# Getting the passage between two stages ready during the first stage's last rows: scan loads behind their own stores, rows of weights, clears and a function table

## The chip, the cores and the metric

The kernel runs on one core of a Trainium2 chip. The core has five engines with instruction queues of their own: TensorE (PE; its weight loads are shown as PEld), VectorE (DVE), ScalarE (ACT), GpSimd (POOL) and SyncE (SP, which here only issues DMAs). They meet through semaphores. Sixteen DMA engines move data between HBM and the on-chip memory (SBUF). The metric is the device time of one execution in microseconds, as the median over runs.

## The reference

Two layers on an input `x` of 32 x 56 x 56 x 256 (fp32), cut to what matters:

```
h = relu(x)
h = depthwise_conv3x3(h, dw_kernel, dilation 2, SAME) + dw_bias
h = h @ pw_kernel + pw_bias                     # 256 -> 256, per pixel
g = h * inv + (beta - moving_mean * inv)        # inv = gamma / sqrt(moving_var + eps)

for point p on the spiral from the centre outwards: # 3136 points, in order
    neigh = mean of g at the 4 neighbours of p  # those inside the image
    y = tanh([g[p], neigh] @ w1 + b1) @ w2 + b2 # a number per image
    g[p] = g[p] + y * w_y                       # later points see this value
```

The second layer is a scan: a point needs the new values of those neighbours that come before it on the spiral.

## The kernel before

**Stage one** makes for every pixel its value after the first layer (256 numbers) and the scan's hidden sums before any update (512 numbers). It goes over 112 image rows (16 images a half, two halves, 56 rows each), seven tiles of 128 pixels a row, 784 tiles in all, software-pipelined by a hand-written `tick` loop that every engine runs through in step. TensorE turns input rows and makes the products (L863 to L871); DVE and ACT do the depthwise convolution, the sums of neighbours and the split of fp32 into a high and a low part (`u_hi`, `u_lo`, three slots used in turn). ACT copies the two results of tile n into `ex[:, n % 4]` (L506, L508) and refills the bank for a later tile with the bias (L556). POOL then scatters the 768 numbers of each of the 128 pixels into `s_px` in HBM, in the order in which the scan wants them (L453, an indirect DMA, counted by `stored[n % 4]`).

**Stage two**, the scan, works on tiles of 128 = 4 rings x 32 images. The spiral's 28 rings run at once, staggered, in seven groups of four rings; a level is one step of all live groups, and 897 tiles in all are done level by level, with seven groups alive for 32 levels, then six, and so on to one. For tile `c`: SP loads its rows of `s_px` into slot `c % 14` of `px_t` with two DMAs (L432); TensorE puts the hidden sums into a PSUM bank (`hand_over(c)`, L883, four tiles ahead) and adds the effect of updated neighbours (`add_sums(c)`, L894); ACT takes the tanh (L565); DVE makes the dot product with `w2` (`dot`, L736) and the new value (`finish`, L744, which sets `out_ready` and so frees the slot for tile c + 14); POOL scatters it to the output (L465).

**The passage.** Most of the scan's tables lie in memory that stage one has used: `px_t` in `dw_rows`, `hist`, `columns` and `shift_sb` in `near`, `v_sel` and `s_rows` in `u_hi`. So each engine waits at the end of stage one before it gets them ready: SP for all 784 scatters and for DVE's clear of `px_t` (`pre_clear`), POOL to the end of its tick loop for its clears (`cleared`), ACT for the last product to make `v_sel` (four copies of `v_rows`, each scaled by a column, L561), DVE for the last product to make `s_rows` (L721, L723). TensorE waits for all results to be copied and for `s_ready`, `v_ready`, `tabs_in` and `cleared`, and only then hands over tiles 0 to 3.

```python
            for i in range(OUT1_SLOTS):                                    # SP, L424
                sp.wait_ge(stored[i], 16 * (TILES1 // OUT1_SLOTS))
            sp.wait_ge(pre_clear, 1)
            for c in range(TILES):
...
            pe.wait_ge(hid_copied, TILES1)                                 # TensorE, L876
            pe.wait_ge(xp_copied, TILES1)
...
            pe.wait_ge(cleared, 1)
            for c in range(AHEAD):
                hand_over(c)
```

Of the kernel before, what the change touches and what calls it, by code (L numbers as in the profile page):

```python
# [8 lines left out]
P = 128  # L9
# [17 lines left out]
OUT1_SLOTS = 4  # L27
PART_TILES = (4, 3)
XP_BANKS = 2

# [47 lines left out]
def ring_of(g, q):  # L78
    return RINGS - Q + 1 - Q * g + q
# [136 lines left out]


TABLES = ("store_row", "wave_row", "coef", "wrap", "sel", "shift")

# [31 lines left out]
def build(nc, x, dwk, dwb, pwk, pwb, gamma, beta, mmean, mvar, w1, b1, w2, b2, wy,  # L251
# [7 lines left out]
    with ctx:  # L259
# [62 lines left out]

        in_uhi = Region(u_hi[:, :, :, :].rearrange("p a b c -> p (a b c)"), U_SLOTS * 2 * CK * HID)
        v_sel = in_uhi.take(V_ROWS * HID).rearrange("p (k n) -> p k n", k=V_ROWS)
        s_rows = in_uhi.take(2 * P).rearrange("p (k n) -> p k n", k=2)

# [73 lines left out]
        def _(sp):  # L400
# [22 lines left out]

            for i in range(OUT1_SLOTS):  # L424
                sp.wait_ge(stored[i], 16 * (TILES1 // OUT1_SLOTS))
            sp.wait_ge(pre_clear, 1)
            for c in range(TILES):
                q0, q1 = held(c)
                if c >= PX_SLOTS:
                    sp.wait_ge(out_ready, c - PX_SLOTS + 1)  # L430
                for h in range(HALVES):
                    sp.dma_start(px_t[HP * h + NB * q0:HP * h + NB * q1, c % PX_SLOTS, :],  # L432
                                 s_px[h][c * HP + NB * q0:c * HP + NB * q1, :]).then_inc(px_in[c % PX_SLOTS], 16)

        @block.gpsimd
        def _(pool):
# [10 lines left out]

            for tick in range(FIRST_TICK, LAST_TICK + 1):
                n = tick - ROW_AT - TILE_LAG - 2
                if 0 <= n < TILES1:  # L450
# [5 lines left out]

            pool.wait_ge(lo_ready, 4 * ROWS)
            pool.memset(hist, 0.0)
            for part in range(2):
                last = pool.memset(columns[part], 0.0)  # L460
            last.then_inc(cleared, 1)
            pool.wait_ge(rows_in, 48)
# [9 lines left out]
        def _(act):  # L472
# [13 lines left out]
            for tick in range(FIRST_TICK, LAST_TICK + 1):  # L486
# [10 lines left out]
                if tick == FILL_TICK:  # L497
                    act.wait_ge(setup_v, SETUP_V)
                    for n in range(XP_BANKS):
                        act.activation(xp_bank(n), bias_all[:, :], ACT.Copy).then_inc(xp_filled, 1)  # L500
                n = tick - ROW_AT - TILE_LAG - 1
                if 0 <= n < TILES1:
# [55 lines left out]

            act.wait_ge(xp_ready, TILES1)
            for i in range(V_ROWS):  # L560
                last = act.activation(v_sel[:, i, :], v_rows[:, :], ACT.Copy, scale=sel_sb[:, i:i + 1])  # L561
            last.then_inc(v_ready, 1)
            for c in range(TILES):
# [14 lines left out]
        def _(dve):  # L578
# [139 lines left out]
            dve.memset(pre_t, 0.0).then_inc(pre_clear, 1)  # L718
            dve.wait_ge(xp_ready, TILES1)

# [77 lines left out]
        def _(pe):  # L798
# [76 lines left out]

            pe.wait_ge(hid_copied, TILES1)  # L876
            pe.wait_ge(xp_copied, TILES1)

            def hand_over(c):
                pe.wait_ge(px_in[c % PX_SLOTS], 16 * HALVES * (c // PX_SLOTS + 1))  # L880
                if c >= BANKS:
                    pe.wait_ge(y_ready, c - BANKS + 1)
                pe.matmul(psum[:, c % BANKS, :], ident[:, :], pre_t[:, c % PX_SLOTS, :], start=True,  # L883
                          stop=False)
# [21 lines left out]
            def idle_products(n, part):  # L906


                for _ in range(n):
                    pe.matmul(psum[:, BANKS + part, :], v_sel[:, 0, 0:P], v_sel[:, 0, :], start=True, stop=True)  # L910

            pe.wait_ge(s_ready, 1)
            pe.wait_ge(v_ready, 1)
            pe.wait_ge(tabs_in, 48)
            pe.wait_ge(cleared, 1)
            for c in range(AHEAD):
                hand_over(c)
            for c in range(TILES):
# [76 lines left out]
```

## Time and profile before

| | |
|---|---|
| time, median of 3 runs | 4501.12 us (4487.58 to 4502.08) |
| the profiled execution | 4502.8 us, span 4501.0 us |
| mean granted TensorE clock | 0.99 of full speed |
| busy share of the span | PE 96%, PEld 74%, DVE 88%, ACT 58%, POOL 47% |
| moved through HBM | 835.5 MB, 186 GB/s over the span |
| stage one ends, scan begins | at about 2991 and 3004 us |

The span runs from the first to the last instruction. Times in rows are microseconds from its start, unless marked ns. Busy shares are averages over two stages that have different limits, and a TensorE counted as busy need not be at its peak, since matmuls are pipelined and their ends are modelled. The granted clock is what the chip gives TensorE: 1.00 is 2.4 GHz, 0.50 is 1.2 GHz.

### The profile page before, as it was taken

Reading aid. Unit: us, or ns where it says so; the run is one execution under the profiler, and the core shown is the slowest. Engines: PE = TensorE matmul, PEld = TensorE weight load, DVE = VectorE, ACT = ScalarE, POOL = GpSimd, SP = SyncE. Lnnn points to the kernel's source line nnn. Section 1 sums busy time; section 2 is a strip of 40 time slices with the busy share of each in tenths; the row PEclk is TensorE's granted clock in tenths of the full one; section 3 lists DMA queues with packets and bytes.
Section 4 is the critical chain, followed back from the end, with each engine's and each line's share of the span. In section 5 each row is a group of like instructions: output and inputs, shape, how many; then the busy total and the mean of one; then the engine's idle time right before and its main releaser. Section 6 shows DMA issues by size and latency. Waiting matters only on the chain. (4 is left out here: it accounts for less than half of the span.)

```text
span 4501.0 us, 62820 instructions
## 1 busy us (share of the span) xinstructions
PE 4313.7 (96%) x21177; PEld 3334.6 (74%) x21177; DVE 3970.0 (88%) x5682; ACT 2614.1 (58%) x4523; POOL 2103.3 (47%) x1694
## 2 busy tenths in 40 slices
PE   3999999999999999999999999989999999999889
PEld 2888888888888888888888888864455555555566
DVE  7999999999998899999999999738899989998874
ACT  3666666666666666666666666544444444444551
POOL 0644434444444334333433443436676766765542
PEclk6999999999999999999999999999999999999999
DMA  4444444444444444444444443459999999998751
GB/s 98 138 144 144 142 146 143 140 148 138 142 147 141 141 149 139 144 144 142 144 144 139 149 139 134 160 187 331 336 347 350 331 312 298 307 286 245 212 167 37
DMA packets 257007, 835.52 MB, mean 186 GB/s; under 512 B 64304, under 2 KB 65584, under 8 KB 256560
## 3 DMA queue, kind: packets, MB, share of 16 engines
q1 hardware_dynamic: 148656, 417.52, 33.0%
q0 software_dynamic: 105776, 411.21, 24.7%
q8 instruction: 172, 2.82, 0.3%
q10 hardware_dynamic: 2256, 2.77, 0.2%
q14 instruction: 147, 1.20, 0.1%
HBM read 420.17 MB, written 425.85 MB: 188 GB/s over the span
## 5 line engine op out<-in xcount | busy, mean ns | idle before, releaser
L453 POOL DMA_INDIRECT s_px<-ex,wave_idx x784 | 1186.7, 1514 | 1804.1 <-ACT ex L508 1753.6
L662 DVE SCALAR_TENSOR_TENSOR dw_rows<-relu_rows,taps,dw_rows 128x1792 f32<-128x1792 f32 x872 | 1800.1, 2075 | 6.0 <-ACT relu_rows L547 5.0
L863 PE MATMUL psum<-w_hi,u_hi 128*128 128x512 f32 x3136 | 1256.0, 401 | 35.0 <-DVE u_lo L712 33.5
L864 PE MATMUL psum<-w_lo,u_hi 128*128 128x512 f32 x3136 | 1227.5, 391 | 0.0
L865 PE MATMUL psum<-w_hi,u_lo 128*128 128x512 f32 x3136 | 1223.7, 390 | 0.0
L465 POOL DMA_INDIRECT out<-x_tok x897 | 912.7, 1018 | 588.3 <-DVE x_tok L744 386.2
L506 ACT ACTIVATE ex<-psum 128x512 f32<-128x512 f32 x784 | 468.7, 598 | 903.3 <-PE psum L865 899.6
L883 PE MATMUL psum<-dw_rows,ident 128*128 128x512 f32 x1666 | 880.1, 610 | 44.3 <-DMA dw_rows<-s_px 28.9
L736 DVE CUSTOM_DVE_ANT_0 psum<-psum,x_tok,b_col 128x512 f32<-128x512 f32 x897 | 677.0, 755 | 154.6 <-ACT psum L565 153.9
L565 ACT ACTIVATE psum<-psum 128x512 f32<-128x512 f32 x897 | 522.0, 582 | 488.8 <-PE psum L894 485.7
L863 PEld LDWEIGHTS psum<-w_hi,u_hi 128*128 128x128 f32 x3136 | 591.4, 189 | 135.7 <-DVE u_lo L712 33.7
L865 PEld LDWEIGHTS psum<-w_hi,u_lo 128*128 128x128 f32 x3136 | 589.2, 188 | 131.8
L864 PEld LDWEIGHTS psum<-w_lo,u_hi 128*128 128x128 f32 x3136 | 592.4, 189 | 95.7
L894 PE MATMUL psum<-u_hi 128*128 128x512 f32 x897 | 619.5, 691 | 43.6 <-ACT u_hi L574 42.8
L883 PEld LDWEIGHTS psum<-dw_rows,ident 128*128 128x128 f32 x1666 | 275.4, 189 | 263.1 <-DMA dw_rows<-s_px 126.7
L744 DVE SCALAR_TENSOR_TENSOR x_tok<-x_tok,near,dw_rows 128x256 f32<-128x256 f32 x897 | 433.0, 483 | 26.5 <-DMA out<-x_tok 22.1
L870 PE MATMUL psum<-pw_lo,u_hi 128*128 128x256 f32 x1568 | 443.4, 283 | 0.0
L871 PE MATMUL psum<-pw_hi,u_lo 128*128 128x256 f32 x1568 | 443.4, 283 | 0.0
L869 PE MATMUL psum<-pw_hi,u_hi 128*128 128x256 f32 x1568 | 439.5, 280 | 0.0
L712 DVE TENSOR_TENSOR u_lo<-near,u_hi 128x1024 fp32r<-128x1024 f32 x224 | 243.7, 1088 | 209.9 <-ACT u_hi L526 209.9
L547 ACT ACTIVATE relu_rows<-psum 128x896 f32<-128x896 f32 x224 | 413.2, 1848 | 21.5 <-DMA dwb_c<-L_conv_dw_bias 10.7
L508 ACT ACTIVATE ex<-psum 128x256 f32<-128x256 f32 x784 | 301.0, 384 | 70.7
(95 smaller groups left out, 4828.4 us busy)
## 6 DMA issues: line engine op xcount, KB each, us to landing
dw_rows<-s_px SPq DMA_DIRECT2D x1230, 192.0 KB
x_tok<-x SPq DMA_DIRECT2D x112, 896.0 KB, 6.9
dw_rows<-s_px SPq DMA_DIRECT2D x338, 144.0 KB
out<-x_tok POOLq DMA_INDIRECT x897
s_px<-ex,wave_idx POOLq DMA_INDIRECT x784, 3.9
dw_rows<-s_px SPq DMA_DIRECT2D x112, 96.0 KB
dw_rows<-s_px SPq DMA_DIRECT2D x114, 48.0 KB
relu_rows<-coef SPq DMA_DIRECT2D x1, 5212.0 KB, 18.4
```

The source lines that it names most:

```text
L453: pool.indirect_dma_start(s_px[n // (H * T)], bass.IndirectOffsetOnAxis(wave_idx[:, n:n + 1], 0), ex[:, n % OUT1_SLOTS, :], None, bounds_c ...
L465: pool.indirect_dma_start(out_rows, bass.IndirectOffsetOnAxis(store_idx[:, c:c + 1], 0), o_t[:, c % OUT_SLOTS, :], None, bounds_check=OUT_ ...
L506: act.activation(ex[:, n % OUT1_SLOTS, 0:HID], psum[:, 4 + n % 2, :], ACT.Copy).then_inc(hid_copied, 1)
L565: act.activation(psum[:, c % BANKS, :], psum[:, c % BANKS, :], ACT.Tanh).then_inc(th_ready, 1)
L662: dve.scalar_tensor_tensor(out=dst, in0=pair_rows(relu_rows, k + ky - 1, c, 2 * kx * NB), scalar=taps[:, c, 3 * ky + kx:3 * ky + kx + 1], ...
L736: dve.tensor_tensor_reduce(out=bank, in0=bank, in1=w2_row, scale=1.0, scalar=b2_col[:, 0:1], op0=ALU.mult, op1=ALU.add, accum_out=y_of(c)) ...
L863: pe.matmul(hid, hi, w_hi[:, k, :], start=k == 0, stop=False)
L864: pe.matmul(hid, hi, w_lo[:, k, :], start=False, stop=False)
L865: last = pe.matmul(hid, lo, w_hi[:, k, :], start=False, stop=k == 2 * CK - 1)
L870: pe.matmul(point, hi, pw_lo[:, k, :], start=False, stop=False, skip_group_check=True)
L883: pe.matmul(psum[:, c % BANKS, :], ident[:, :], pre_t[:, c % PX_SLOTS, :], start=True, stop=False)
L894: pe.matmul(psum[:, c % BANKS, :], s_rows[:, part, :], v_sel[:, row, :], start=False, stop=True, skip_group_check=by_act(c)).then_inc(pre_ ...
```

## The change

Six edits, all around the passage:

1. SP no longer waits for all scatters before the first scan load. A new function `last_stores()` works out for each scan tile the last scatter that writes any of its rows; in the load loop SP waits for that many scatters whenever the number grows. The wait for `pre_clear` stays ahead of the loop.
2. `v_sel` and `s_rows` move to the one slot of `u_hi` and `u_lo` that the last image row doesn't use (`FREE_SLOT`, slot 2), so they can be written once tile 776 is through.
3. ACT makes `v_sel` inside its tick loop, ahead of the copies of tile 782, and runs a one-column Tanh behind it, which brings the function's table with it.
4. DVE makes `s_rows` after tile 776 instead of after tile 783.
5. POOL does its clears inside its tick loop, ahead of the scatter of tile 777.
6. TensorE hands over tiles 0 to 3 ahead of its waits for the tables; the wait for the last copies splits: the one for `hid_copied` stands ahead of the hand-over of tile 4, the one for `xp_copied` ahead of the first `add_sums`.

```diff
+FREE_SLOT = (2 * ROWS - 3) % U_SLOTS
...
+def last_stores():
+    last = [0] * TILES
+    at_group = {ring_of(g, q): (g, q) for g in range(GROUPS + 1) for q in range(Q)}
+    for r in range(RINGS + 1):
+        for i in range(max(1, 8 * r)):
+            p = ring_point(r, i)
+            if p is not None:
+                c = TILE_AT[i, at_group[r][0]]
+                last[c] = max(last[c], ((HALVES - 1) * H + p[0]) * T + p[1] // WI)
+    return last
...
-        v_sel = in_uhi.take(V_ROWS * HID).rearrange("p (k n) -> p k n", k=V_ROWS)
-        s_rows = in_uhi.take(2 * P).rearrange("p (k n) -> p k n", k=2)
+        v_sel = u_hi[:, FREE_SLOT, :, :]
+        s_rows = u_lo[:, FREE_SLOT, 0, 0:2 * P].rearrange("p (k n) -> p k n", k=2)
...
-            for i in range(OUT1_SLOTS):
-                sp.wait_ge(stored[i], 16 * (TILES1 // OUT1_SLOTS))
             sp.wait_ge(pre_clear, 1)
+            through = 0
+            last = last_stores()
             for c in range(TILES):
+                if last[c] >= through:
+                    through = last[c] + 1
+                    for i in range(OUT1_SLOTS):
+                        sp.wait_ge(stored[i], 16 * len(range(i, through, OUT1_SLOTS)))
...
             for tick in range(FIRST_TICK, LAST_TICK + 1):                  # POOL
+                if tick == LAST_TICK - T:
+                    pool.wait_ge(lo_ready, 4 * ROWS)
+                    pool.memset(hist, 0.0)
+                    for part in range(2):
+                        last = pool.memset(columns[part], 0.0)
+                    last.then_inc(cleared, 1)
...                                                                        # (taken out behind the loop)
+                if tick == LAST_TICK - 3:                                  # ACT
+                    act.wait_ge(xp_ready, TILES1 - T)
+                    for i in range(V_ROWS):
+                        last = act.activation(v_sel[:, i, :], v_rows[:, :], ACT.Copy, scale=sel_sb[:, i:i + 1])
+                    last.then_inc(v_ready, 1)
+                    act.wait_ge(conv_step, CONV_BEFORE[PAIRS])
+                    act.activation(taps[:, 0, 0:1], taps[:, 0, 0:1], ACT.Tanh)
...                                                                        # (taken out behind the loop)
             dve.memset(pre_t, 0.0).then_inc(pre_clear, 1)                  # DVE
-            dve.wait_ge(xp_ready, TILES1)
+            dve.wait_ge(xp_ready, TILES1 - T)
...
-            pe.wait_ge(hid_copied, TILES1)                                 # TensorE
-            pe.wait_ge(xp_copied, TILES1)
             def hand_over(c):
+                if c == 4:
+                    pe.wait_ge(hid_copied, TILES1)
                 pe.wait_ge(px_in[c % PX_SLOTS], 16 * HALVES * (c // PX_SLOTS + 1))
...
+            for c in range(AHEAD):
+                hand_over(c)
             pe.wait_ge(s_ready, 1)
             pe.wait_ge(v_ready, 1)
             pe.wait_ge(tabs_in, 48)
             pe.wait_ge(cleared, 1)
-            for c in range(AHEAD):
-                hand_over(c)
+            pe.wait_ge(xp_copied, TILES1)
             for c in range(TILES):
```

## Rows read from the trace of the kernel before

**Rows 1.** The page's DMA row, the span in 40 slices, tenths.

```profile
DMA  4444444444444444444444443459999999998751
```

**Rows 2.** Windows: us, busy (count) of each engine, PE clock, DMA share, GB/s.

```profile
2973.00:2991.00 18.00, 18.00 (x97) 15.50 (x95) 0.28 (x1) 6.96 (x15) 4.87 (x5) 1.00 0.31 123
...
2998.00:3003.60 5.60, 5.33 (x6) 1.70 (x7) 0.00 (x0) 0.00 (x0) 0.00 (x0) 0.50 0.98 261
```

**Rows 3.** Timeline of PE around the seam: start, length, instruction, idle before.

```profile
2990.90 0.28 PE L871 MATMUL psum<-pw_hi,u_lo 128*128 128x256 f32 x1
...
2998.05 2.05 PE L883 MATMUL psum<-dw_rows,ident 128*128 128x512 f32 x2 [6.88 <-DMA dw_rows<-s_px]
...
3004.24 0.80 PE L894 MATMUL psum<-u_hi 128*128 128x512 f32 x1
3005.15 1.12 PE L883 MATMUL psum<-dw_rows,ident 128*128 128x512 f32 x2
3005.71 0.79 PE L894 MATMUL psum<-u_hi 128*128 128x512 f32 x1
...
3011.26 1.12 PE L883 MATMUL psum<-dw_rows,ident 128*128 128x512 f32 x2 [0.16 <-DMA dw_rows<-s_px]
...
3022.32 0.79 PE L894 MATMUL psum<-u_hi 128*128 128x512 f32 x1
...
3023.41 0.79 PE L894 MATMUL psum<-u_hi 128*128 128x512 f32 x1
...
3028.19 1.13 PE L883 MATMUL psum<-dw_rows,ident 128*128 128x512 f32 x2 [0.48 <-DMA dw_rows<-s_px]
```

**Rows 4.** SP's queue: its timeline at the seam, and its waits.

```profile
2995.56 17.96 SPq L432 DMA_DIRECT2D dw_rows<-s_px  x29
...
SPq L425 <- DMA s_px<-ex,wave_idx: 27.5, 1, 27.5
```

**Rows 5.** Timeline of DVE around the seam.

```profile
2967.25 6.03 DVE L718 MEMSET dw_rows<- 128x7168 f32 x1 [1.56 <-issue]
...
3007.83 0.48 DVE L744 SCALAR_TENSOR_TENSOR x_tok<-x_tok,near,dw_rows 128x256 f32<-128x256 f32 x1
```

**Rows 6.** Timeline of ACT at the end of stage one.

```profile
2987.04 0.60 ACT L506 ACTIVATE ex<-psum 128x512 f32<-128x512 f32 x1 [1.94 <-PE psum L865]
...
2990.50 0.60 ACT L506 ACTIVATE ex<-psum 128x512 f32<-128x512 f32 x1 [2.36 <-PE psum L865]
2991.21 0.38 ACT L508 ACTIVATE ex<-psum 128x256 f32<-128x256 f32 x1
2991.49 2.54 ACT L561 ACTIVATE u_hi<-v_rows,sel_sb 128x512 fp32r<-128x512 f32 x4
2994.05 1.28 ACT L565 ACT_TABLE_LOAD   x1
```

**Rows 7.** Timeline of POOL: one scatter of stage one, and the first clear.

```profile
2978.54 0.97 POOL L453 DMA_INDIRECT s_px<-ex,wave_idx  x1 [2.49 <-ACT ex L508]
...
2993.34 1.67 POOL L458 MEMSET near<- 128x1856 f32 x1
```

**Rows 8.** Windows of L894 alone, and what L883 waited for, 3020 to 3240.

```profile
3020.00:3100.00 80.00, 34.56 (x50) 9.39 (x50) 1.00 1.03 335
...
3500.00:3600.00 100.00, 49.71 (x72) 13.67 (x72) 1.00 1.03 327
...
  DMA dw_rows<-s_px: 81.0, 140
```

**Rows 9.** The load queue's packets, MB and share, 3002 to 3012 and 3020 to 3100.

```profile
q1 hardware_dynamic: 1044, 2.57, 103.8%
...
q1 hardware_dynamic: 8210, 20.14, 77.5%
```

**Rows 10.** Timeline of ACT while the coefficient table was loaded.

```profile
2903.97 0.60 ACT L506 ACTIVATE ex<-psum 128x512 f32<-128x512 f32 x1 [3.64 <-DMA s_px<-ex,wave_idx]
```

**Rows 11.** The page's DMA issues: count, KB, us from issue to landing.

```profile
relu_rows<-coef SPq DMA_DIRECT2D x1, 5212.0 KB, 18.4
```

More of the change, by code:

```diff
@@ L321, in build @@
         wy_row = in_x.take(C)
-        in_uhi = Region(u_hi[:, :, :, :].rearrange("p a b c -> p (a b c)"), U_SLOTS * 2 * CK * HID)
-        v_sel = in_uhi.take(V_ROWS * HID).rearrange("p (k n) -> p k n", k=V_ROWS)
-        s_rows = in_uhi.take(2 * P).rearrange("p (k n) -> p k n", k=2)
+        v_sel = u_hi[:, FREE_SLOT, :, :]
+        s_rows = u_lo[:, FREE_SLOT, 0, 0:2 * P].rearrange("p (k n) -> p k n", k=2)
         su_near = Region(near[:, :, :, :].rearrange("p a b c -> p (a b c)"), N_SLOTS * CK * NROW)
@@ L455, in _ @@
                                             oob_is_err=False).then_inc(stored[n % OUT1_SLOTS], 16)
[L457 to L461, printed above, removed]
             pool.wait_ge(rows_in, 48)
@@ L556, in _ @@
                     act.activation(xp_bank(n), bias_all[:, :], ACT.Copy).then_inc(xp_filled, 1)
[L559 to L562, printed above, removed]
             for c in range(TILES):
```

## The prediction, on record before the change was run

> **What bounds the kernel now.** I read three things in order: what the DMA engines do over the whole span, what happens around 2991 us where the convolution stage gives way to the scan, and which wait sets the pace of the scan's first few hundred tiles.
>
> The page's DMA row [rows 1] shows the DMA engines 3 to 5 tenths busy through the first stage and 9 tenths or more in nine of the last thirteen slices. So the two stages have different limits, and a gain at the seam is worth only what the scan's own limit lets through.
>
> The seam itself is in [rows 2, 3]. TensorE's last matmul of stage one starts at 2990.90; its next one, the first `hand_over`, starts at 2998.05, and the first `add_sums` at 3004.24. From 2998 to 3003.6 its granted clock is 0.50, half of full speed, the 1.2 GHz level: it had worked without a break up to 2991, sat idle for 7 us, and starts the scan at half clock. The reason stands in the SP queue [rows 4]: 27.5 us of waiting at L425 for the last scatter into `s_px`, and only then the first scan load, at 2995.56. Everything else the scan needs is made in the same gap, one after the last products: `s_rows` on DVE (L721, L723), `v_sel` and the table load on ACT [rows 6], the clears on POOL [rows 7].
>
> After the seam the loads set the pace. SP issues them every 17.96 / 29 = 0.62 us [rows 4], 1.24 us a tile, but they land slower: the hand-overs that wait for them are those of tile 4 at 3005.15 and of tile 8 at 3011.26, which is 1.53 us a tile, and tile 18's at 3028.19, 1.69 us a tile [rows 3]. From 3020 to 3240 the weight loads of `hand_over` waited 81.0 us for those DMAs, 140 times in 288 instructions, two to a tile: nearly one wait for every tile [rows 8]. In 3020 to 3100 a tile takes 80 / 50 = 1.60 us at a DMA share of 1.03; in 3500 to 3600 it takes 100 / 72 = 1.39 us [rows 8]. I take 1.39 us as what the compute engines can do, with seven groups alive as with the six of that stretch; it is an upper bound, since the DMA share is 1.03 there too. So up to about tile 150 (144 tiles in that window, behind the first ten) the scan is a stream of loads, and the question for this change is how much earlier that stream runs.
>
> **The change, part by part.**
>
> *Loads behind their own stores.* SP no longer waits for all 784 scatters, only for the last one that a tile reads. Working through the spiral, the first 14 tiles are the ring points with index 0 and 1, all in the image's rows 0 to 28, so the last of their scatters is number 591 of 784, issued more than 600 us before. The 31 places where the wait grows are four semaphore tests each, long true. What SP now waits for is `pre_clear`: DVE's 6.03 us memset from 2967.25, done at 2973.28 [rows 5]. So the first load goes out at 2973.3 instead of 2995.56, and 28 loads fill the 14 slots. The first one took 2.5 us from issue to hand-over (2995.56 to 2998.05) [rows 3, 4], so tile 0 is in at 2975.8 and tile 13 at 2975.8 + 13 x 1.53 = 2995.7 if the loads keep the scan's rate. If they must give way to the scatters, which hold 0.31 of the DMA engines from 2973 to 2991 [rows 2], a tile takes 1.53 / 0.69 = 2.22 us until the scatters end at about 2995.4; nine tiles are in by then and tile 13 comes at 2975.8 + 9 x 2.22 + 4 x 1.53 = 3001.9.
>
> *TensorE's order.* The four first `hand_over`s go ahead of the waits and start behind the last product, at 2991.0. No 7 us of idleness means no half clock; at full speed a tile (a pair of L883 and one L894) costs 3023.41 - 3022.32 = 1.09 us [rows 3]. Four pairs alone are then under 4.4 us; I take 4.0. The first `add_sums` starts at 2995.0, against 3004.24: 9.2 us earlier. Its new wait for `xp_copied` of all 784 is over at 2991.21 + 0.38 = 2991.6 [rows 6], well before.
>
> *Rows of weights and table on ACT.* Four copies, 2.54 us, one table load, 1.28 us, and a one-column Tanh, put at no more than 0.6 (the 512-column copy's price): 4.0 to 4.4 us [rows 6]. They go in behind tile 781's fill, that is at 2987.04 - 1.94 = 2985.10, and end at 2989.1 to 2989.5. Queued behind them is the copy of tile 782, ready at 2987.04, so it starts 2.1 to 2.5 us late and its two copies end before 2990.6; the last tile's copy was to start at 2990.50. Cost on the path: 0 to 0.1 us. The cover is the 1.94 and 2.36 us of idleness before those two copies; without it the last tile's copies would end at 2991.6 + 4.4 = 2996.0, 1.0 us after TensorE wants them.
>
> *Clears on POOL and `s_rows` on DVE.* The clears, 1.67 us plus two short ones [rows 7], now stand ahead of the scatter of tile 777 at about 2969; scatters are 3.46 us apart and 0.97 us long there, so they fit. `s_rows` moves behind tile 776 and DVE is busy for 0.28 of the 18 us from 2973 to 2991 [rows 2]. Both cost nothing; if a clear were late by all of its 2.2 us, `ex` has four slots and a scatter's slot is wanted only 2990.50 - 2978.54 = 11.96 us after its issue [rows 6, 7].
>
> *The sum.* Two chains lead into the scan. The compute chain gains 9.2 us. The load chain: tile 14 needs the slot of tile 0, which `finish(0)` frees. Before, that was 3008.31, 4.07 us after the first `add_sums` [rows 3, 5]; tile 1 now follows 1.09 instead of 1.47 us behind tile 0, so 3.7 us: 2995.0 + 3.7 = 2998.7. Tile 14 is in 2.5 us later, 3001.2; by then the first 14 are in too, in the better case. Tile 18 follows after four tiles at 1.53 to 1.69: 3007.3 to 3008.0 against 3028.19, that is 20.2 to 20.9 us earlier. In the worse case tile 13 comes at 3001.9, tile 14 at 3003.4 and tile 18 at 3009.8: 18.4 us. Which chain rules? Compute starts 9.2 us ahead of before and needs 1.39 us a tile where the loads need 1.60, so it closes the remaining 11 us in 11 / 0.21 = 52 tiles; from there on TensorE waits for loads again, as before, and the loads bound at least 150. So the load chain's gain is what reaches the rest of the scan, whose pace nothing in the change touches: 20 us, with 18.4 and 20.9 as bounds.
>
> The profiled execution took 4502.8 us, 1.8 us more than its span, and the runs have a median of 4501.12 (4487.58 to 4502.08). Off that median, 20 us give **4481**; off the profiled one, 4483. I say 4482. About 0.3%, 13.5 us, is what a measurement can tell from no change here; the forecast clears it by 6 us.
>
> **Rivals.**
>
> *Only the gap on TensorE counts (4492, "same").* If the scan's compute needs 1.60 us a tile by itself, the filled slots buy nothing and only the 9.2 us remain. For it: 1.39 us is from a later stretch, with other groups alive. Against it: 81.0 us of waits for loads in the very stretch [rows 8]; an engine that is itself the limit doesn't wait. Chance 0.13.
>
> *Loads and scatters get in each other's way (4486 to 4490, on either side of the bound).* Loads slower than the worse case, or stage one stretched. For it: at 2903.97 ACT stood 3.64 us waiting for a scatter [rows 10], while one table load of 5.2 MB [rows 11] was under way, and the 28 new loads carry as much: 14 tiles of 128 x 768 fp32 numbers are 5.5 MB. A 3.6 us stall of that kind at the very end, once or twice, and loads at 2.22 us a tile leave 11 to 15 us of the 18.4. Against it: the load queue moved 104 packets per us alone (1044 in 10 us) and 103 beside the stores (8210 in 80 us) [rows 9]. Chance 0.13. The Trainium skill, "DMA: Bandwidth & Descriptors", section "Issuing engines are not separate DMA queues", says that transfers issued from different engines all end on the same 16 DMA engines and interleave. By that rule alone every scatter would be paid for by the loads: the estimate is then the worse case above, 18.4 us and 4483.
>
> *The loads don't start early (4498, "same").* If the `pre_clear` memset were held up, or the waits for stores came true late, only the unhalved clock remains, about half of the 6.2 us from the first hand-over to the first `add_sums`, 3 us. Against it: 2973.28 is on record for the memset. Chance 0.05.
>
> *The scan settles into a slower pace (4514, slower).* From 3004 to 3500 the DMA engines have no room left: 496 us at 1.39 to 1.60 us a tile, some 330 tiles [rows 8]. If with compute ahead the stores fall in step with the loads so that a tile takes 0.1 us more over that stretch, 33 us are lost and 13 net; 0.06 us a tile is the point at which the gain is gone. Against it: beside stores the loads did not slow [rows 9]. Chance 0.07.
>
> **How the numbers follow.** The forecast has 0.62; its own range is 4478 to 4486. Faster by over 0.3%: 0.62, less 0.02 for runs as scattered as those shown, and half of the second rival, 0.06: 0.66. Within 0.3%: 0.02 + 0.07 + 0.13 + 0.05 = 0.27. Slower: 0.07. The range that takes in the forecast and the first two rivals reaches to 4494; its low end, 4472, leaves room for a run 10 us below its fellows, as one of the three shown lies 13.5 below.
>
> **What would show it.** Scan loads from about 2973 in the SP queue; first L883 at 2991 and first L894 at about 2995, at full clock; no wait of L883 on DMA for about the first 50 tiles, then the same waits as before; the hand-over of tile 18 no longer waiting, its data there by 3008; every later stage of the scan 18 to 21 us earlier. Wrong would be: stage one's last product later than 2991.2, ACT waiting for a scatter at tile 782 or 783, or a shift of the scan that shrinks from its start to its end.

## The result, and the profile after

The changed kernel took 4476.31 us in the median of 20 runs (4459.83 to 4489.29), the kernel before 4495.78 us in the median of 20 runs beside it (4482.86 to 4513.16). The medians lie 19.5 us apart; the ratio of the paired rounds is 0.9953 with an interval of 0.994 to 0.9967, 15 to 27 us. It is faster by more than the 0.3% that the prediction took as the bound. The forecast was 4482. It took its 20 us off the times of the kernel before known then, 4501.12 and 4502.8; off the 4495.78 of these twenty runs they give 4476. So the gain came out as forecast, and the time itself 6 us lower because the base was 5 to 7 us too high. The two kernels' runs overlap widely; it takes the medians to see 20 us.

The profiled execution took 4465.83 us, its span 4464.0, against 4502.8 and 4501.0 before. That is a difference of 37 us, nearly twice that of the medians. Most of what follows serves to find out which of the two numbers belongs to the change.

First the seam. These are PE's timeline around stage one's last product (start, length, instruction, idle time before it), to be held against [rows 3]:

```profile
2990.24 0.28 PE L896 MATMUL psum<-pw_hi,u_lo 128*128 128x256 f32 x1
2990.36 3.60 PE L908 MATMUL psum<-dw_rows,ident 128*128 128x512 f32 x8
2993.40 0.79 PE L919 MATMUL psum<-u_hi,u_lo 128*128 128x512 f32 x1
2994.03 1.02 PE L908 MATMUL psum<-dw_rows,ident 128*128 128x512 f32 x2
2994.48 0.79 PE L919 MATMUL psum<-u_hi,u_lo 128*128 128x512 f32 x1
```

L908 is the `hand_over` that was L883, L919 the `add_sums` that was L894. The eight hand-over matmuls start 0.12 us behind the last product, without idle time, and the first `add_sums` follows at 2993.40: 3.2 us behind the last product's start, where it was 13.3 us (3004.24 less 2990.90).

The SP queue, its timeline and one of its waits, against [rows 4]:

```profile
2972.66 28.12 SPq L451 DMA_DIRECT2D dw_rows<-s_px  x34
...
SPq L451 <- DVE dw_rows L743: 5.2, 1, 5.2
```

The first load goes out at 2972.66 instead of 2995.56, and the 27.5 us wait for the last scatter is gone; what SP waits for now is DVE's memset. The other engines' moves, in DVE's, ACT's and POOL's timelines, against [rows 5 to 7]:

```profile
2966.59 6.03 DVE L743 MEMSET dw_rows<- 128x7168 f32 x1 [1.56 <-issue]
...
2996.60 0.48 DVE L769 SCALAR_TENSOR_TENSOR x_tok<-x_tok,near,dw_rows 128x256 f32<-128x256 f32 x1
...
2984.38 2.55 ACT L526 ACTIVATE u_hi<-v_rows,sel_sb 128x512 fp32r<-128x512 f32 x4
2986.95 1.28 ACT L529 ACT_TABLE_LOAD   x1
2988.24 0.20 ACT L529 ACTIVATE taps<-taps 128x1 f32<-128x1 f32 x1
2988.35 0.58 ACT L535 ACTIVATE ex<-psum 128x512 f32<-128x512 f32 x1
...
2989.85 0.60 ACT L535 ACTIVATE ex<-psum 128x512 f32<-128x512 f32 x1 [0.64 <-PE psum L890]
2990.56 0.38 ACT L537 ACTIVATE ex<-psum 128x256 f32<-128x256 f32 x1
...
2968.46 1.68 POOL L471 MEMSET near<- 128x1856 f32 x1
...
2970.97 0.97 POOL L479 DMA_INDIRECT s_px<-ex,wave_idx  x1 [0.43 <-issue]
```

ACT's insertion makes the copy of tile 782 start 1.9 us before stage one's last product, where it used to start 3.9 us before it; the copy of the last tile still waits 0.64 us for TensorE, so it isn't late. The scatter behind the clears has 0.43 us of idleness left in front of it: it isn't late either.

Two windows (us, busy time and count of PE, PEld, DVE, ACT, POOL, the granted clock, DMA share, GB/s), against [rows 2]:

```profile
2973.00:2991.00 18.00, 18.00 (x94) 15.29 (x94) 0.29 (x1) 10.73 (x22) 4.86 (x5) 1.00 0.94 308
2998.00:3003.60 5.60, 5.60 (x21) 3.30 (x20) 5.50 (x17) 2.65 (x7) 3.89 (x4) 1.00 0.97 282
```

The last 18 us of stage one now use the DMA engines at 0.94 instead of 0.31, and TensorE is granted its full 2.4 GHz in the scan's first microseconds instead of half of it. What the loads and the scatters do to each other in 15 of these 18 us stands in the DMA view of 2976 to 2991 (queue, packets, MB, share of 16 engines; then median us from issue to landing):

```profile
q1 hardware_dynamic: 1369, 3.37, 72.6%
q0 software_dynamic: 319, 1.57, 27.6%
...
s_px<-ex,wave_idx POOLq DMA_INDIRECT x4, 6.3
```

The loads get 91 packets per us (1369 / 15), against 104 alone [rows 9], and 3.37 MB in 15 us is 1.75 us for a tile of two loads of 192 KB. The scatters keep about the share that they had (27.6%; 30.4% in the same window before, with nothing else under way) and land in 6.3 us, where those of that window took 3.0 before. ACT waits for none of them from 2973 to 2996: `ex` has four slots.

Then the scan's pace: windows of L919 alone, and what L908 waited for from 3020 to 3240, against [rows 8]:

```profile
3020.00:3100.00 80.00, 38.17 (x56) 10.43 (x55) 1.00 1.04 355
3500.00:3600.00 100.00, 48.59 (x71) 13.27 (x70) 1.00 1.03 322
...
  DMA dw_rows<-s_px: 48.1, 84
```

The scan's early stretch makes 56 tiles in 80 us instead of 50 (a second profile of the kernel before, shown below as "before, again", makes 53); the later one is as it was. The waits for loads from 3020 to 3240 fall from 81.0 to 48.1 us, but they don't vanish. These sums hold the waits of the weight loads and those of the matmuls behind them, so a tile can count twice: 67.7 us in 96 waits and 13.3 us in 44 before, 43.2 in 67 and 4.8 in 17 now. So before, two tiles in three waited and not nearly every tile, as the prediction read it; now it is a little under half. The first wait comes at tile 30.

**Where the 37 us between the two profiled spans come from.** I measure each `add_sums` against the start of stage one's last product, which takes stage one out. The distances in us, worked out from the starts of that line in the timeline of each execution:

```
                            first  tile 28  tile 57  tile 225  tile 801    last
before                       13.3     60.1    104.8     348.3    1234.7  1499.9
change                        3.2     40.3     82.4     319.8    1198.2  1463.6
difference                   10.1     19.8     22.4      28.5      36.5    36.3
```

So 19.8 us are there at tile 28, and 16.5 more come in behind it, on a path that the change doesn't touch. This either contradicts the prediction, which had the lead constant, or is chance of two executions. Repeats had to tell.

### The profile page after: what moved, and what is told of

The parts are those of the page before. It is cut to its first block and busy times, and to the rows that moved or that the text cites. A ratio compares the mean times of both kernels' runs of the same rounds, so it can differ in the third digit from the quotient of the medians.

```text
span 4464.0 us, 62881 instructions
## 1 busy us (share of the span) xinstructions
PE 4300.5 (96%) x21177; PEld 3339.1 (75%) x21177; DVE 3966.0 (89%) x5682; ACT 2612.2 (59%) x4524; POOL 2092.0 (47%) x1694
## 5 line engine op out<-in xcount | busy, mean ns | idle before, releaser
L908 PE MATMUL psum<-dw_rows,ident 128*128 128x512 f32 x1666 | 872.6, 606 | 21.8 <-DVE near L761 10.5
L919 PE MATMUL psum<-u_hi,u_lo 128*128 128x512 f32 x897 | 620.7, 692 | 42.8 <-ACT u_lo L599 42.0
L908 PEld LDWEIGHTS psum<-dw_rows,ident 128*128 128x128 f32 x1666 | 276.9, 188 | 224.1 <-issue 131.7
L894 PE MATMUL psum<-pw_hi,u_hi 128*128 128x256 f32 x1568 | 439.5, 280 | 0.0
```

Source lines behind the costliest of these rows:

```text
L919: pe.matmul(psum[:, c % BANKS, :], s_rows[:, part, :], v_sel[:, row, :], start=False, stop=True, skip_group_check=by_act(c)).then_inc(pre_ ...
```

## Experiments

The theory on trial: the load stream's early start is worth some 12 of the 20 us and the compute chain the rest. The main rival: only TensorE's gap counts, and the loads are hidden anyway. Each run's ratio is to runs of the kernel before on the same chip.

**The loads alone, and all but the loads.** The first kernel is the one before with `last_stores` alone:

```diff
-            for i in range(OUT1_SLOTS):
-                sp.wait_ge(stored[i], 16 * (TILES1 // OUT1_SLOTS))
             sp.wait_ge(pre_clear, 1)
+            through = 0
+            last = last_stores()
             for c in range(TILES):
+                if last[c] >= through:
+                    through = last[c] + 1
+                    for i in range(OUT1_SLOTS):
+                        sp.wait_ge(stored[i], 16 * len(range(i, through, OUT1_SLOTS)))
```

The second is the changed kernel with those lines as they were before: edits 2 to 6 without edit 1.

> Of the change only the early loads (SP's waits for each tile's own stores); TensorE's order and ACT, DVE and POOL as before. Load-chain theory (the scan's times follow the moment from which loads run without a gap): the first hand-over comes with the clears at about 2995.4 and, after more than 4 us of idleness, at half clock, so the first add_sums at about 3002, 2 us earlier than before; but its 14 tiles are in, tile 0's slot is free at about 3006, tile 14's loads go out 7 us earlier than before and land with no queue ahead of them, so tile 28's hand-over and everything behind it is 10 to 12 us earlier: 0.9973 to 0.9978 of before. TensorE-gap theory (only the moment of the first add_sums counts): 2 us, 0.9995.

> The whole change but its loads: SP waits for all 784 scatters again. Load-chain theory: the first hand-over again waits for the first load, at about 2998, the granted clock falls as before, and the scan runs as before: 0 to 1 us, 0.9998 to 1.0. Rival (the moved rows of weights, clears, table and order on TensorE are worth something by themselves): the tables were ready 2995.4 at the latest before, so up to the 9 us that the first add_sums gained in the whole change, 0.998.

The loads alone: 4485.36 us against 4501.39, ratio 0.9964 (0.9948 to 0.998). PE's timeline and two windows of that kernel:

```profile
2995.45 5.87 PE L901 MATMUL psum<-dw_rows,ident 128*128 128x512 f32 x8 [4.48 <-POOL near L478]
3000.75 0.80 PE L912 MATMUL psum<-u_hi 128*128 128x512 f32 x1
...
2990.90:2995.40 4.50, 0.07 (x1) 0.00 (x0) 0.62 (x2) 4.11 (x6) 3.03 (x4) 0.74 1.03 382
2995.40:3000.70 5.30, 5.25 (x7) 2.25 (x8) 0.00 (x0) 0.00 (x0) 0.00 (x0) 0.58 0.33 124
```

The loads have stopped being the wait at the seam: TensorE waits for POOL's clears now, 4.48 us, falls to a clock of 0.58, and its first `add_sums` comes 10.1 us behind the last product, 3.2 earlier than before. Yet tile 28 is at 48.3 instead of 60.1, 11.8 us earlier, and the median gains 16 (9 to 23 by the interval). If only TensorE's gap counted, the gain would have been some 3 us throughout.

All but the loads: 4501.4 against 4501.39, ratio 1.0002 (0.9984 to 1.002). One wait of its SP queue, and PE's timeline:

```profile
SPq L439 <- DMA s_px<-ex,wave_idx: 27.5, 1, 27.5
...
2999.47 2.08 PE L903 MATMUL psum<-dw_rows,ident 128*128 128x512 f32 x2 [6.78 <-DMA dw_rows<-s_px]
...
3005.89 0.80 PE L914 MATMUL psum<-u_hi,u_lo 128*128 128x512 f32 x1
```

The tables and clears are ready early, and TensorE stands still for the first load anyway. Five of the six edits are worth nothing by themselves that the runs show; the interval leaves room for 7 us faster or 9 us slower. Beside the first edit they are worth something: the first `add_sums` of the change stands 6.9 us ahead of that of the loads alone, and tile 28 7.9 us (40.4, the mean of three profiles shown below, against 48.3). In the medians they are worth 12.9 us where both kernels ran on one chip (4472.44, the change's second measurement, against 4485.36); by the ratios of the change's three measurements, 0.9932, 0.9953 and 0.9965, against 0.9964, it is 14, 5 and 0 us. The medians don't fix it better than that; the timeline does.

**Seven tiles early.** The changed kernel, but the loads from tile 7 on wait for all scatters:

```diff
             for c in range(TILES):
+                if c == 7:
+                    last[c] = TILES1 - 1
                 if last[c] >= through:
```

> The change, but SP waits for all 784 scatters ahead of tile 7's loads, so only seven tiles are loaded during stage one. The first add_sums stands where it stands in the change (3.2 us after stage one's last product, about 10 us earlier than before). Load-chain theory: tile 7's loads go out at about 2995.5 instead of 3004.6 and land at about 2998; from there 1.55 us a tile as before, so tile 18 is handed over 13 us earlier than before instead of 20, the first wait of TensorE for loads comes at tile 7, and the scan from tile 57 on is 12 to 14 us earlier than before: 0.997. TensorE-gap theory: as the change, 0.9945 to 0.995.

4484.91 us against 4498.44, ratio 0.9971 (0.9955 to 0.9987). PE's timeline, and a window:

```profile
2994.30 3.60 PE L910 MATMUL psum<-dw_rows,ident 128*128 128x512 f32 x8
2997.33 0.79 PE L921 MATMUL psum<-u_hi,u_lo 128*128 128x512 f32 x1
...
3002.59 1.12 PE L910 MATMUL psum<-dw_rows,ident 128*128 128x512 f32 x2 [1.20 <-DMA dw_rows<-s_px]
...
3005.34 2.07 PE L910 MATMUL psum<-dw_rows,ident 128*128 128x512 f32 x2 [1.40 <-DMA dw_rows<-s_px]
3006.43 1.42 PE L921 MATMUL psum<-u_hi,u_lo 128*128 128x512 f32 x1
...
3003.00:3010.00 7.00, 5.60 (x10) 2.59 (x9) 3.17 (x10) 1.16 (x2) 2.92 (x3) 0.62 1.04 274
```

The compute chain is exactly the change's, 3.2 us from the last product to the first `add_sums`. From tile 7 on TensorE waits for loads, and the clock falls to 0.62. Tile 28 is at 51.3, 8.8 us earlier than before, where the change has it 19.8 earlier. So with the same start of compute, 11 us hang on the loads of tiles 7 to 13 alone, what the second drop of the clock costs included. I had expected 12 to 14 us from tile 57 on; there it is 7.7 us (94.9 against the mean 102.6 of three profiles of late loads, shown below). My pace of the loads was too quick: from tile 8 to tile 18 their packets end 1.66 us apart a tile, where I had 1.55. And I had not counted that TensorE's clock would drop a second time. In the median the gain is 13.5 us (6 to 20), so the medians alone don't tell this kernel from the change; the timeline does.

**Half the bytes.** If the rest of the gain is the load stream's, it must vanish when the stream is thin. Two kernels, the change and the one before, load only the first 64 partitions of each tile; the other half of the scan's inputs is never loaded, so half of its numbers are missing, while every compute instruction runs as before.

```diff
-                for h in range(HALVES):
+                for h in range(1):
...
-                pe.wait_ge(px_in[c % PX_SLOTS], 16 * HALVES * (c // PX_SLOTS + 1))
+                pe.wait_ge(px_in[c % PX_SLOTS], 16 * (c // PX_SLOTS + 1))
```

(ACT's and DVE's waits on `px_in` change alike.)

> The change with half of each tile's load left out (only the first 64 partitions are loaded, so half of the scan's numbers are missing); every engine's work is as in the change. It measures what the compute engines need by themselves, which I put at 1.39 us a tile. If loads bound the scan behind the seam, TensorE's waits for them go, tiles 28 to 113 take 1.33 to 1.40 instead of 1.45 to 1.51 us, tile 225 comes at 300 to 315 us after stage one's last product instead of 321, and the whole is 10 to 30 us under the change; and if the runs' scatter comes from full DMA engines, it shrinks. If the compute chain rules as soon as the 14 slots are filled, tile 225 stays within 3 us of 321.

> The kernel before with half of each tile's load left out (only the first 64 partitions are loaded, so half of the scan's numbers are missing), the counterpart of the run with half the bytes of the change (4427.9 us). With loads out of the way only the compute chain is left, so the change's worth at half the bytes is what it moves the first add_sums, some 9 to 10 us: about 4437 to 4439 us here, first add_sums 12 to 13 us behind stage one's last product, tile 225 at 306 to 308 against 297.9. If the 20 us of the change came from something other than the load stream (the clock, the tables), they should be there at half the bytes too: about 4448.

The change at half the bytes: 4427.9 us (4423.38 to 4428.59). The kernel before at half the bytes: 4436.41 (4432.92 to 4437.99), so the change is worth 8.5 us there. These two ran on different chips, so the medians are the weaker evidence; by their ratios to the kernel before (0.9838 and 0.9868, with intervals that overlap) it would be 13.5 us. The timeline doesn't hang on that. The first `add_sums` behind the last product are 3.2 and 11.4 us: a difference of 8.2, found again at tile 28 (38.8 and 47.1: 8.3) and at the last tile (1422.6 and 1431.9: 9.3). Without a bound by loads the change is worth the compute chain alone. With it, it is worth 19.3 at tile 28. The other 11 go with the load stream.

The first of the two expectations was too small: I had put the whole at 10 to 30 us under the change and tile 225 at 300 to 315. It came 48 us under the change's 4476.31, with tile 225 at 297.9. So full loads cost the scan more than I had thought, and far beyond tile 150: from tile 225 to tile 801 the change takes 886.7 us in the mean of its three profiles, and 859.5 at half the bytes.

The same kernel tells what compute needs by itself. Windows of L919 and the waits of L908 from 3020 to 3240, change at half the bytes:

```profile
3020.00:3100.00 80.00, 43.42 (x62) 11.57 (x61) 1.00 0.81 247
3500.00:3600.00 100.00, 48.50 (x73) 13.58 (x72) 1.00 0.72 213
...
  issue: 45.1, 139
```

80 / 62 is 1.29 us a tile in the early stretch, with no wait for a DMA left; 1.37 in the later one. I had taken 1.39 for both.

**Seventeen slots.** If the loads' lead is what counts, more of it should count more. The changed kernel with three more slots, in bytes that are free by then, and no `pre_t` clear in front of the first load:

```diff
-PX_SLOTS, OUT_SLOTS, BANKS, AHEAD = 14, 6, 6, 4
+PX_SLOTS, OUT_SLOTS, BANKS, AHEAD = 17, 6, 6, 4
+DW_SLOTS = 14
...
+        px_t = [in_dw.take(HID + C) for _ in range(DW_SLOTS)] + [in_relu.take(HID + C)]
+        u_rest = u_lo[:, FREE_SLOT, 1:4, :].rearrange("p k n -> p (k n)").bitcast(f32)
+        px_t += [u_rest[:, i * (HID + C):(i + 1) * (HID + C)] for i in range(PX_SLOTS - DW_SLOTS - 1)]
...
-            sp.wait_ge(pre_clear, 1)
+            sp.wait_ge(xp_ready, TILES1 - T)
...
-            dve.memset(pre_t, 0.0).then_inc(pre_clear, 1)
```

> The change, with three more slots for loaded tiles (17, the new ones in free parts of the coefficient's and u_lo's memory) and without the clear of pre_t, so loads begin behind the last u_lo at about 2967.3 instead of 2972.7. Load-chain theory: tile 16 is in by about 2999, tile 17 with the slot of tile 0 at about 3001.6 against 3006.3 in the change, so TensorE meets its first wait for loads near tile 50 instead of 29 and the scan is 4 to 5 us earlier from there: 0.9940 to 0.9945 of before. TensorE-gap theory: the first add_sums stands where it stood, no gain over the change, 0.9953.

> The seventeen slots once more, beside the change on the same chip. Load-chain theory: 4 to 5 us under the change, tile 113 at 159 to 161 us behind stage one's last product against 163 to 167; by the first pair of runs the lead was there at tile 113 and gone at tile 225. If it is gone there again (319 to 322), the pace of the load stream eats it; if tile 225 comes at 315 to 317, the first profile was scatter.

4478.7 us (ratio 0.9951, 0.9931 to 0.997) and, repeated, 4479.05 (0.9958, 0.994 to 0.9976): no gain over the change. The loads did start earlier. The SP queue, and all that L910 (the hand-over) waited for from 2998 to 3075, seventeen slots:

```profile
2967.68 18.64 SPq L454 DMA_DIRECT2D dw_rows<-s_px  x28
...
  issue: 18.0, 43
  DVE near L763: 2.3, 5
```

The same waits in the first profile of the change:

```profile
  DMA dw_rows<-s_px: 14.9, 26
  issue: 6.2, 17
  DVE near L761: 0.9, 2
```

In that profile of the change 14.9 us of these waits are for loads, and with seventeen slots none. But the second profile of the change has hardly any in the same stretch either, and the change at half the bytes has none. The first two lines are from the one, the last from the other:

```profile
  issue: 15.3, 43
  DMA dw_rows<-s_px: 1.6, 3
...
  issue: 14.3, 49
```

So two things must not be read into these lines. "issue" is time in which the engine waited for nothing that the profile shows, and 14 to 16 us of it are there in those two runs and in that of the next experiment, where loads hardly ever come last, with 18.0 and 19.4 in the two profiles of seventeen slots. So most of it is no cost of full DMA engines. And where TensorE meets the loads again differs between executions of one kernel: at tiles 30, 52 and 29 in three profiles of the change, at 108 and 69 with seventeen slots.

Tile 57 comes at 80.7 and 82.0 with seventeen slots, against 79.2 to 82.6 in the change. I had expected tile 113 at 159 to 161: it came at 159.7 in the first profile and at 167.0 in the second, against 163.9 to 167.0 in the change; and tile 225 came at 319.3 and 328.9, the second outside of both cases that I had named. From tile 28 to tile 57 a tile takes 1.37 to 1.38 us here. That is not the slots': it is 1.36 in the change's second profile and 1.33 in the kernel of the next experiment, which waits for no load before tile 80, all at a DMA share of 1.03 or 1.04; at half the bytes it is 1.30. So beside full DMA engines compute is 0.02 to 0.08 us a tile slower in this stretch. One part shows: with seventeen slots DVE waits for earlier output scatters there (1.3 and 0.9 us in the two profiles), in the kernel of the next experiment and at half the bytes not at all. The rest I didn't separate.

Why more lead brings nothing is not shown step by step, but one figure bears on it. From tile 28 to tile 801 the DMA engines move some 363 MB in every kernel with full loads, at a share of 0.98, seventeen slots included (1170.7 and 1169.5 us for that stretch, 1157.9 to 1179.7 in the change). Engines that are already full have little room to turn a lead into pace. What is shown is that three more slots, and loads that start 5 us earlier, bring nothing that can be measured.

**Tables and clears at the end.** The changed kernel with edits 3 to 5 undone (ACT's rows and table, DVE's `s_rows`, POOL's clears behind their loops again), one execution:

```diff
-                if tick == LAST_TICK - 3:
-                    act.wait_ge(xp_ready, TILES1 - T)
...
-            dve.wait_ge(xp_ready, TILES1 - T)
+            dve.wait_ge(xp_ready, TILES1)
```

> The change with the rows of weights, the function's table, the clears and s_rows back behind stage one's last product (loads early, TensorE's new order kept). Load-chain theory: the four hand-overs run as in the change, then TensorE waits for the clears, about 4.7 us after the last product, so the first add_sums comes 5.0 to 5.5 us after it instead of 3.2, tile 0's slot is free 2 us later and everything behind shifts by 2 us; the 2 us are the worth of the moves on ACT, DVE and POOL. Rival: they hide behind the hand-overs, 0.

It took 4466.83 us, which by itself says nothing among executions this far apart. The timeline does:

```profile
2992.74 3.60 PE L902 MATMUL psum<-dw_rows,ident 128*128 128x512 f32 x8
2997.39 0.48 PE L913 MATMUL psum<-u_hi,u_lo 128*128 128x512 f32 x1 [1.05 <-POOL near L479]
```

The first `add_sums` waits 1.05 us for the clears and stands 4.8 us behind the last product instead of 3.2; at tile 28 it is 40.9 against 39.7 to 41.2. The three moves are worth 1.6 us at the seam (I had expected 2) and nothing that can be read at tile 28. What carries the gain is edit 1, and with it the order on TensorE (edit 6): this kernel has both, and has the change's lead.

**The same kernels again.** The change twice more, and the kernel before once more with a profile; no edit.

> The change once more, beside the others on the same chip. 0.9953 of before by the runs so far. Its profile: if the 37 us between the two profiled spans, where the medians differ by 19.5, are scatter between executions, this one's scan should show other paces in the stretches from tile 28 to 497 while the seam (first add_sums, tile 18's hand-over) stands within 1 us; if the seam itself is worth 37 us, the span should again be near 4464.

> The kernel before once more, for a second profile. If the scatter between executions lies in the scan and not at the seam, the first add_sums stands again 13.3 us and tile 28 about 59 us behind stage one's last product, and the pace of tiles 225 to 641 differs from the first profile's by some hundredths of a us a tile.

> The change a third time, to stand beside the seventeen slots. 0.994 to 0.995 of before; first add_sums 3.2, tile 28 at 39.7 to 40.5, tile 225 at 319 to 323 us behind stage one's last product.

The change: 4472.44 us (ratio 0.9932, 0.9914 to 0.9949) and 4480.21 (0.9965, 0.9946 to 0.9984). The profiled executions, all measured from stage one's last product, in us as above:

```
                            first  tile 28  tile 57  tile 225  tile 801    last
before                       13.3     60.1    104.8     348.3    1234.7  1499.9
before, again                13.4     60.8    102.0     339.5    1227.6  1492.9
all but the loads            13.5     58.1    101.1     337.9    1224.4  1489.6
mean of these three          13.4     59.7    102.6     341.9    1228.9  1494.1
change                        3.2     40.3     82.4     319.8    1198.2  1463.6
change, again                 3.2     39.7     79.2     322.0    1208.7  1473.8
change, third                 3.2     41.2     82.6     325.6    1220.8  1486.1
mean of these three           3.2     40.4     81.4     322.5    1209.2  1474.5
difference of the means      10.2     19.3     21.2      19.4      19.7    19.6
loads alone                  10.1     48.3     90.1     328.7    1229.9  1495.6
seven tiles early             3.2     51.3     94.9     336.4    1210.7  1476.5
```

The gain is complete at tile 28, 19.3 us, and still 19.6 at the end. Up to tile 28 executions of one kernel agree within 1.5 us (the three before-like ones within 2.7); at tile 801 those of the change are 22.6 us apart, so that the means agree so well from there on is partly luck, and the medians' 19.5 (15 to 27) is the better evidence for the end. From tile 801 to the last it is 265.1 to 265.8 us in all of them. So the 37 us between the first two profiled spans are 0.7 from stage one (2990.90 to 2990.24), 19.8 from the change, and 16.5 of spread between executions, which arises in the middle of the scan. The seam stood in the repeats, as expected. Other expectations missed: between the two profiles of the kernel before I had looked for the difference at tiles 225 to 641, which take 616.8 and 616.3 us, and it lies ahead of tile 225; and the third measurement of the change came out a little above all that I had named for it (0.9965, tile 28 at 41.2, tile 225 at 325.6). A late row of one execution (loads alone at the last tile, 1495.6) is no measure of its kernel; its tile 28 is, and its median.

No kernel here that does the whole computation is measurably faster than the change: the seventeen slots' intervals overlap it in all three of its measurements.

## Why the prediction came out as it did

*The load chain decides: right.* Three kernels with the same compute or the same loads show it: seven tiles early has the change's start of compute and less than half of its lead at tile 28 (8.4 of 19.3 us), the loads alone have 11.4 us there (48.3 against the mean 59.7), and at half the bytes, where the changed kernel waits for no load at all, 8.3 us are left. All the rest without the loads is worth nothing. The rival that only TensorE's gap counts falls by these. The two chains are not a sum of separate gains, though: 7.9 us of the 19.3 are there only when the loads and the order on TensorE come together.

*The sum, 20 us with bounds 18.4 to 20.9: right in the result,* 19.3 at tile 28 and 19.5 between the medians. Its base was a little off. It counted from the start of tile 18's hand-over before, 3028.19; counted off in the load queue's packets, that tile's data were in at 3026.2, and in the change at 3007.0. Behind stage one's last product that is 35.3 and 16.7 us, so the load stream itself runs 18.5 us earlier, at the lower bound.

*First load at 2973.3: right.* It went out at 2972.66.

*The loads keep 1.53 us a tile, or 2.22 if they give way to the scatters: it was between the two,* 1.75 in 2976 to 2991. The packets of tile 13 end at 2998.8, behind the better case's 2995.7 and ahead of the worse one's 3001.9. The Trainium skill, "DMA: Bandwidth & Descriptors", section "Issuing engines are not separate DMA queues", says that transfers of different issuers interleave on the same 16 engines. The trace agrees in kind: scatters of that stretch land in 6.3 us, and the loads lose packets (91 for 104 per us). It cost nothing at the seam, since no hand-over waits for a load before tile 29 in any of the three profiles of the change.

*Four pairs of hand-over in 4.0 us: mis-sized.* They took 3.04 us (2990.36 to 2993.40), and the compute chain gains 10.2 us, not 9.2. I had used the 1.09 us of a pair with its `add_sums` as a ceiling and taken a value close under it; eight matmuls in a row, with nothing between them, take 3.60 us to the end of the last.

*Compute needs 1.39 us a tile: mis-sized.* It was read from a stretch with other groups alive and the DMA engines full, and called an upper bound, but then used as the value. At half the bytes it is 1.29 to 1.31 in the early tiles, and beside full DMA engines 1.33 to 1.38 where no load is waited for. The sum made of it the meeting of compute and loads after 52 tiles. The three profiles of the change have it at tiles 30, 52 and 29, so the one that agrees is no confirmation. The time doesn't hang on it: the load stream's lead is there by tile 18.

*No wait for about the first 50 tiles: wrong in two profiles of three,* by the same step.

*Nearly one wait for every tile before: misread.* The 81.0 us and 140 waits are those of the weight loads and of the matmuls together; two tiles in three waited. The argument that it served, that TensorE waited for loads in that stretch, holds with 96 of 144 tiles as well.

*Tile 18's data in by 3008: right,* 3007.0. *No half clock: right,* 1.00 in the window of [rows 2]. *ACT's copy of tile 782 2.1 to 2.5 us late, at no cost: nearly right;* it was 1.97 us late, and the last copy was on time. *Clears at no cost: right.*

*Every later stage 18 to 21 us earlier: right in the means of three profiles each (19.3 to 21.2), wrong in the first pair,* where the shift grew to 36 us. The prediction named a shift that shrinks as the sign of error and did not think of one that grows; a difference between two executions holds both the change and their spread, and one pair of profiles can't tell them apart.

*The slower pace (4514)* did not come: from tile 28 to the end the change takes 1434.1 us in the mean of three profiles, the late loads 1434.4. Single profiles of the change lie 21.7 us apart there, so the agreement to 0.3 us is luck; that the pace is the same within several us is not.

## What to carry to other kernels

Where a stage that is bound by its loads follows one that isn't, find what the first loads really depend on (here, stores issued 600 us before) and wait for that alone. How much lead pays is a matter of measurement: here seven tiles loaded early gave 8.4 us at tile 28, fourteen gave 19.3, and seventeen no more. Such a lead can be read behind the seam where the loads begin to bind again, here at tile 28, to 1 or 2 us, while the kernel's total needs a median over many executions to show the same 20 us. Preparing the other engines early was worth nothing before the loads were early too, and some 8 us once they were, nearly all of it by the order on TensorE.

## What the runs showed of the hardware

Executions of the change agree within 1.5 us at tile 28 and lie up to 22.6 us apart at tile 801, and this goes with full DMA engines. With full loads, at a DMA share of 0.98 from tile 28 to tile 801, the changed kernel's twenty runs lie between 4459.83 and 4489.29; at half the bytes, with a share of 0.68 there, five runs lie within 5.2 us of each other and the kernel before's six within 5.1. From tile 801 on, in the slices where the page's DMA row falls off as in [rows 1], profiles repeat to 0.7 us. That the full DMA engines cause the spread is the nearest reading, not shown: the kernels with half the bytes also leave out half of the inputs.

Beside full DMA engines compute is slower even where it waits for no load: 1.33 to 1.38 us a tile against 1.30, tiles 28 to 57.
